# Two graph layers in one kernel: when the second layer's weights, first x, Q and K and the first layer's last norms are worked on

### What does this kernel compute?

```python
# layer 1 (the kernel's layer0): x -> x2
q, k, v = heads8(x @ wq + bq), heads8(x @ wk + bk), heads8(x @ wv + bv)
p = softmax(q @ k.T / sqrt(48) + adj)
x1 = rmsnorm(x + (p @ v) @ wo + bo, alpha1, gamma1)
y = rmsnorm(x1 + silu(x1 @ w1 + b1) @ w2 + b2, alpha2, gamma2)
x2 = layernorm(x + y)
# layer 2 (the kernel's layer1): x2 -> out
q, k, v = heads12(x2 @ Wq.T), heads12(x2 @ Wk.T), heads12(x2 @ Wv.T + bv)
p = softmax(q @ k.T / sqrt(384) + 2 * adj)        # rows that are all zero give 0
out = layernorm(x2 + (p @ v) @ Wo.T + bo)
```

### What does the change do?

Three things move, and three counts of filling matmuls change. The loads of Wq and Wk and of layer 2's first x are issued in step 31 and split at its end; Wv and Wo are loaded and split in step 32. Q and K of layer 2's group 0 (`next_qk`) are computed in step 32, right behind PV of group 31. In step 32 the output projection of group 31 stands one feed-forward pair earlier. The last norms of group 31 stand in VectorE's, ScalarE's and GpSimd's order behind work of layer 2's steps 0 and 1, and its stores behind step 2. The fills of 40 (before step 33) and 80 (in layer 2's step 0) are gone, those of 30 and 45 at the start are 26 and 38.

```diff
-FILL_FIRST, FILL_LAST, FILL_QK, FILL_OUT = 64, 40, 80, (22, 16)
+FILL_PV, FILL_FIRST, FILL_OUT = (26, 38), 64, (22, 16)
...
 # SyncE, layer 1
-            def load_next():
-
-                sp.wait_ge(o_mm, TILES * NG)
-                for i, piece in enumerate(next_pieces[0:3]):
-                    load_piece(sp, piece, next_loaded[i], by_block=True)
+            def load_next(i):
+
+                if i < 2:
+                    sp.wait_ge(s_mm, NG)
+                elif i == 2:
+                    sp.wait_ge(pv_mm, TILES * NG)
+                else:
+                    sp.wait_ge(next_lo, 1)
...
                     load_x(g)
+                if new and not nxt:
+                    load_next(0)
+                    load_next_x()
+                    load_next(1)
+                if back and not new:
+                    load_next(2)
+                    load_next(3)
...
-                if ffn and not new and back:
-                    load_next_x()
-                    load_next()
...
 # TensorE, layer 1
+            def next_qk():
+
+                pe.wait_ge(shared["next_xt_lo"], 1)
+                pe.wait_ge(next_lo, 2)
+                pe.wait_ge(silu_done, FP * (NG - 2))
+                for u in range(3):
+                    if u == 2:
+                        pe.wait_ge(ctx_done, TILES * NG)
+                    for s in range(2):
+                        n, m = divmod(2 * u + s, KT)
+                        for k in range(KT):
+                            r = mm3(A[u][:, s * GROUP:(s + 1) * GROUP],
+                                    [W[("wq", "wk")[n]][j][:, k, m * P:(m + 1) * P] for j in range(2)],
+                                    [xt[j][:, k, :] for j in range(2)], k == 0, k == KT - 1)
+                    r.then_inc(shared["qk_mm"], 1)
+
...
                 ffn2(f, 0, new)
+                if back and not new:
+                    for t in range(TILES):
+                        attn_out(f + 1, t, new)
                 ffn1(f, 3, new, back)
                 ffn2(f, 1)
-                if back:
+                if back and new:
...
                 if new:
                     scores(g)
+                if back and not new:
+                    next_qk()
                 feed_forward(g - 2, new, back)
...
             step(NG, new=False, nxt=False)
-            fill("w1", FILL_LAST)
             step(NG + 1, new=False, nxt=False, back=False)
...
 # ScalarE, layer 1: step 31, then step 32 in its own order
+                if new and not nxt:
+                    high(next_pieces[0], next_loaded[0], 64, next_hi)
+                    next_x()
+                    high(next_pieces[1], next_loaded[1], 64, next_hi)
...
+            def step_last():
+
+                b, f, e = NG - 1, NG - 2, NG - 3
+                for u in range(3):
+                    take_next_q(u)
+                for p in range(2):
+                    hidden(f, p)
+                ctxt_high(b)
+                hidden(f, 2)
+                variance(e)
+                for t in range(TILES):
+                    square(x1, y1_done, ssq1, sq1_done, TILES * b + t + 1, t, ctxt[:, t, :])
+                for p in range(3, 5):
+                    hidden(f, p)
+                high(next_pieces[2], next_loaded[2], 64, next_hi)
+                hidden(f, 5)
+                act.wait_ge(o_mm, TILES * NG)
+                high(next_pieces[3], next_loaded[3], 16 * H1, next_hi)
+                x1t_high(b)
+                mean_square(f)
...
 # VectorE, layer 1, step 31
                 layer_norm(e, g + 1 if new else NG)
+                if new and not nxt:
+                    low(next_pieces[0], next_hi, 1, next_lo)
+                    next_x()
+                    low(next_pieces[1], next_hi, 2, next_lo)
...
 # layer 2, TensorE, then VectorE
-            for u in range(3):
-                qk(0, u)
...
-                if front and not back:
-                    fill(PV_BANK[1], FILL_QK)
...
-            last["vector"][0]()
-            last["vector"][1]()
...
                         find_magnitude(g, t)
                         invert_sum(g, t)
+                if front and not late:
+                    last["vector"][g]()
```

More of the change, by code:

```diff
@@ L47 @@
 SCALE0, SCALE1 = float(DH0) ** -0.5, float(D) ** -0.5
+QK_SCALE = (0.5 * SCALE1) ** 0.5
 N_TURNED = TILES * P // 32
-FILL_FIRST, FILL_LAST, FILL_QK, FILL_OUT = 64, 40, 80, (22, 16)
+FILL_PV, FILL_FIRST, FILL_OUT = (26, 38), 64, (22, 16)
 def head_blocks(heads):
@@ L102, in layer0 @@
         sizes = [("x_bo", TILES * D), ("x_res", TILES * D),
-                 ("q", KT * GROUP), ("k", 4 * GROUP), ("spare", 6 * GROUP), ("v_nat", TILES * 2 * VE),
-                 ("v_rows", GB * VE), ("unused", GB * VE), ("p", TILES * S), ("pt", TILES * S),
+                 ("q", KT * GROUP), ("k", 4 * GROUP), ("unused", GB * VE), ("v_nat", TILES * 2 * VE),
+                 ("v_rows", GB * VE), ("p", TILES * S), ("pt", TILES * S),
                  ("ctx", TILES * D), ("x1", TILES * D), ("x1_b2", TILES * D), ("silu", 2 * 512),
@@ L110, in layer0 @@
         xt_raw, turned_raw = shared["xt_raw"][:], v["ctx"]
+        spare = shared["qk"][:].rearrange("p m n -> p (m n)")
         x_bo, x_res, ctxt, x1, x1_b2, z, blocks = (
@@ L172, in layer0 @@
         WK, WQ, WV, WO = range(KT - 1, KT + 3)
-        next_pieces = [(n, next_w[m], attn_W[n], 0, KT, start["k"] + i * SLOT)
-                       for i, (n, m) in enumerate(zip(("wq", "wk", "wv", "wo"), ("Wq", "Wk", "Wv", "Wo")))]
+        next_pieces = [(n, next_w[n.capitalize()], attn_W[n], 0, KT, at)
+                       for n, at in (("wq", start["k"]), ("wk", None), ("wv", start["v_nat"]), ("wo", start["k"]))]
         N_W1 = F // 512
-        w1_slots = [work[:, start[n]:start[n] + KT * 512].rearrange("p (k c) -> p k c", k=KT) for n in ("x1", "spare")]
+        w1_slots = [ap.rearrange("p (k c) -> p k c", k=KT) for ap in (work[:, start["x1"]:start["x1"] + KT * 512], spare)]
         w1_slots.append(hid_stage[0][:])
@@ L180, in layer0 @@
         w2_slots += [hid_stage[1][:].rearrange("p r c -> p (r c)")[:, i * D:(i + 1) * D] for i in range(4)]
-        w2_slots += [work[:, start[n] + i * D:start[n] + (i + 1) * D] for n, k in (("spare", 4), ("x_res", 2)) for i in range(k)]
+        w2_slots += [ap[:, i * D:(i + 1) * D] for ap, k in ((spare, 4), (v["x_res"], 2)) for i in range(k)]
         spread = v["p"][0:KT, 0:2 * D].rearrange("p (b d) -> p b d", b=2)
@@ L192, in stage @@
             _, _, _, _, k, at = piece
-            return work[:, at:at + k * D].rearrange("p (k c) -> p k c", k=k)
+            ap = spare[:, 0:k * D] if at is None else work[:, at:at + k * D]
+            return ap.rearrange("p (k c) -> p k c", k=k)
         def load_piece(sp, piece, loaded, by_block):
@@ L312, in load_w2 @@
                     sp.dma_start(w2_slots[i], w["w2"][i * P:(i + 1) * P, :]).then_inc(w2_loaded[i // 2], 16)
-            def load_next():
-                sp.wait_ge(o_mm, TILES * NG)
-                for i, piece in enumerate(next_pieces[0:3]):
-                    load_piece(sp, piece, next_loaded[i], by_block=True)
+            def load_next(i):
[5 more added lines that the diff above has]
+                    sp.wait_ge(next_lo, 1)
+                if i < 3:
+                    load_piece(sp, next_pieces[i], next_loaded[i], by_block=True)
+                    return
                 for n in range(H1):
@@ L321, in load_next @@
                     k, j = divmod(n, P // DH1)
-                    sp.dma_start(stage(next_pieces[3])[j * DH1:(j + 1) * DH1, k, :],
-                                 next_w["Wo"][(2 * hp + r) * DH1:(2 * hp + r + 1) * DH1, :]).then_inc(next_loaded[3], 16)
+                    sp.dma_start(stage(next_pieces[i])[j * DH1:(j + 1) * DH1, k, :],
+                                 next_w["Wo"][(2 * hp + r) * DH1:(2 * hp + r + 1) * DH1, :]).then_inc(next_loaded[i], 16)
             def load_next_x():
@@ L352, in step @@
                         store_x1(b, t)
+                if back and not new:
+                    load_x1t(b)
+                if not back:
+                    load_res(f)
                 store_x2(e)
-                if back:
+                if back and new:
                     load_x1t(b)
                 store_x2t(e)
-                if ffn:
+                if back:
                     load_res(f)
-                if ffn and not new and back:
-                    load_next_x()
-                    load_next()
             def begin():
@@ L541, in ffn1 @@
                     pe.wait_ge(w1_lo, p // 2 + 1)
+                if isinstance(f, int) and f == NG - 2 and p < 3:
+                    pe.wait_ge(shared["q_done"], p + 1)
                 if p < 3 and new:
@@ L642, in begin @@
                 scores(1)
-                fill("wq", 30)
+                fill("wq", FILL_PV[0])
                 wait_for_pv(0, True)
@@ L650, in begin @@
                 pe.wait_ge(ctx_done, 2)
-                fill("wq", 45)
```

(78 more changed lines are left out.)

### What does the profiler show before the change?

The page is one execution under the profiler, slowest core; times in us unless marked ns, Lnnn a source line. Parts: engine busy times, 40 slices in busy tenths (PEclk is TensorE's granted clock), DMA queues, the critical chain, the costliest instruction groups (busy, mean ns, idle before and its releaser), DMA issues.

```text
span 1927.4 us, 60766 instructions
## 1 busy us (share of the span) xinstructions
PE 1885.5 (98%) x23481; PEld 1853.4 (96%) x23481; DVE 1279.8 (66%) x2507; ACT 1084.8 (56%) x2366; POOL 496.6 (26%) x615
## 2 busy tenths in 40 slices
PE   7899999999999999999999999999999999999997
PEld 7899999999999999999999999999999999999997
DVE  6566666666666666666666666654577777777775
ACT  4365555655555654556555565544466666666665
POOL 0121113121122121221211312112134444444443
PEclk9899999999999999999999999999999999999999
DMA  7544444444444434444444344445222333333232
GB/s 190 155 113 108 118 133 109 126 119 109 128 117 118 126 110 128 122 112 123 118 111 136 109 124 116 112 119 122 60 79 84 87 89 90 90 90 90 83 89 68
DMA packets 268686, 213.49 MB, mean 111 GB/s; under 512 B 142816, under 2 KB 251104, under 8 KB 268640
## 3 DMA queue, kind: packets, MB, share of 16 engines
q1 hardware_dynamic: 268640, 212.85, 40.2%
HBM read 120.33 MB, written 79.69 MB: 104 GB/s over the span
## 4 chain that ended last, share of the span: by engine, by line
PE 90%; DMA 2%; SPq 2%; DVE 2%; ACT 1%; issue 1%; POOL 0%; ACTq 0%; POOLq 0%; DVEq 0%
PE a_bank L446 30%; PE a_banks L446 29%; PE b_bank L1444 15%; PE b_banks L1444 5%; PE b_banks L1496 2%; PE a_banks L519 2%; PE b_bank L1515 2%; PE b_banks L1488 2%; PE a_bank L499 2%; SPq L263 1%; DMA xt_raw<-in_xT 0%; PE a_bank L578 0%; DMA ctx_turned<-a_work 0%; DMA a_work<-ctx_turned 0%; DMA xt_raw<-x2T 0%
## 5 line engine op out<-in xcount | busy, mean ns | idle before, releaser
L446 PE MATMUL a_bank<-a_x1t_hi,a_w_hi 128*128 128x256 f32 x1152 | 328.2, 285 | 4.1 <-DVE a_x1t_lo L939 4.1
L446 PE MATMUL a_bank<-a_x1t_lo,a_w_hi 128*128 128x256 f32 x1152 | 325.1, 282 | 0.0
L446 PE MATMUL a_bank<-a_x1t_hi,a_w_lo 128*128 128x256 f32 x1152 | 324.9, 282 | 0.0
L757 ACT ACTIVATE a_work<-a_bank,a_b 128x256 f32<-128x256 f32 x384 | 160.3, 469 | 201.5 <-PE a_bank L446 201.1
L446 PE MATMUL a_banks<-a_w_hi,a_hid_hi 128*128 128x384 f32 x768 | 258.7, 337 | 2.1 <-DVE a_hid_lo L954 2.1
L954 DVE TENSOR_TENSOR a_hid_lo<-a_work,a_hid_hi 128x512 fp32r<-128x512 f32 x192 | 130.7, 694 | 192.8 <-ACT a_hid_hi L762 192.8
L446 PE MATMUL a_banks<-a_w_lo,a_hid_hi 128*128 128x384 f32 x768 | 258.7, 337 | 0.0
L446 PE MATMUL a_banks<-a_w_hi,a_hid_lo 128*128 128x384 f32 x768 | 258.6, 337 | 0.0
L446 PEld LDWEIGHTS a_bank<-a_x1t_hi,a_w_hi 128*128 128x128 f32 x1152 | 218.8, 190 | 6.4 <-DVE a_x1t_lo L939 4.4
L446 PEld LDWEIGHTS a_bank<-a_x1t_lo,a_w_hi 128*128 128x128 f32 x1152 | 221.3, 192 | 0.0
L446 PEld LDWEIGHTS a_bank<-a_x1t_hi,a_w_lo 128*128 128x128 f32 x1152 | 218.0, 189 | 0.0
(11 more groups left out here) (177 smaller groups left out, 5628.2 us busy)
## 6 DMA issues: line engine op xcount, KB each, us to landing
a_work<-in_x SPq DMA_DIRECT2D x64, 384.0 KB, 3.2
p_turned<-a_work SPq DMA_DIRECT2D x256, 64.0 KB, 2.2
a_work<-p_turned SPq DMA_DIRECT2D x32, 512.0 KB, 3.2
xt_raw<-in_xT SPq DMA_DIRECT2D x32, 384.0 KB, 3.9
ctx_turned<-a_work SPq DMA_DIRECT2D x256, 48.0 KB, 1.7
a_work<-ctx_turned SPq DMA_DIRECT2D x32, 384.0 KB, 3.4
x_turned<-a_work SPq DMA_DIRECT2D x256, 48.0 KB, 1.7
a_work<-x_turned SPq DMA_DIRECT2D x32, 384.0 KB, 3.8
```

Of the source, the lines that this page charges most:

```text
L446: r = pe.matmul(out, lhs[a], rhs[b], start=first and n == 0, stop=last and n == 2)
L757: r = act.activation(silu[:, p % 2, s * GROUP:(s + 1) * GROUP], A[p % 3][:, s * GROUP:(s + 1) * GROUP], ACT.Silu, bias=b1[:, m:m + 1])
```

### What were the times without the change?

| what | value |
| --- | --- |
| time, median of 3 runs | 1922.04 us (1919.75 to 1927.74) |
| the profiled execution: its own time, its span | 1929.19 us, 1927.4 us |
| TensorE matmul, busy | 1885.5 us (98%) |
| VectorE, ScalarE, GpSimd, busy | 66%, 56%, 26% |
| DMA, mean over the span | 111 GB/s |
| granted TensorE clock, mean | 0.993 |

### What did the forecast say?

The prediction took TensorE to bound the whole kernel: of about 23 us in idle time and unread matmuls, 13 us come back as waits and lower clock, so 10 to 11 us are won: 1911.5 us, between 1904 and 1919 us.

### Did it help?

Run time stayed within half a per cent, down by 0.32%.

The changed kernel takes 1916.6 us (median of 20 runs, 1913.7 to 1921.82), against 1922.64 us of the kernel before in the same session: ratio 0.9968, interval 0.9961 to 0.9976. That is 6 us, or 4.6 to 7.5 us, where 10 to 11 us were predicted. The time lies inside the predicted 1904 to 1919 us; the gain of 0.32% falls in the band within 0.5%, which had 0.39 of the chance against 0.54 for a larger gain. Run once more beside two other kernels it read 0.9959 (0.9947 to 0.9972).

What follows compares the result with a forecast made beforehand.

Steps and rivals of the forecast that it cites:

- TensorE has about 23 us to give back: Between the layers: fills of 9.8 and 5.0 us, waits of 3.8, 2.1 and 0.9, slow matmuls 1.3; about 23 us.
- Fewer fills at the start give nothing: At the kernel's start: shorter fills win no time, since PV there waits for its data.
- About 2.5 us of wait ahead of the early Q and K: Before layer 2's early Q and K: VectorE splits two weights and x only behind its norm, about 2.5 us.
- 2.5 us for the context of group 31 and 1 us for its x1t: Group 31: context begins behind x1t, covered by one feed-forward pair, about 2.5 us of wait; its x1t about 1 us.
- 6 us of wait ahead of the second Q and K, and 1 us of clock: Layer 2's group 1: x loads behind stores of group 30's norm, 6 us idle; lower clock behind it, 1 us.
- The late norms cost nothing further on: Layer 2, behind the second Q and K: the forecast sum put down no wait for the deferred norms.
- slower case: Step 31: loads of 1.6 MB delay turned x1 and context, later stages by 6 us, VectorE's softmax 6 more; 1924 us.

### Why the time fell by 6 us and not by 11

The main cause of the gain: the loads and splits of layer 2's weights and first x left the place between layer 1's last feed-forward part and its norms, together with an earlier projection of group 31 and an earlier load of the residual. With this part alone (Q and K of layer 2's group 0 and the last norms put back to their old places) the kernel took 0.9973 of the time before (0.9964 to 0.9983), 5 us less. The traces show where. Before, the splits of Wv and Wo stood right ahead of the norm of group 30, behind which x of layer 2's group 1 is loaded:

```profile
1362.73 1.36 DVE wv_lo L909
1364.09 1.27 DVE wo_lo L909
1365.36 0.48 DVE a_work L1049 x2
```

With this part alone that norm began 94.2 us after the PV of step 31 (93.4 in the changed kernel) instead of 100.2. Between it and the norm of group 31 another 3.3 us went: VectorE idled 1.8 instead of 7.1 us for the residual, which before was loaded only behind the stores, but 4.8 instead of 2.7 us for group 30's store of x2. How the 5 us split among splits, projection and residual load was not tried.

What kept the largest part of the time on offer, 23 us of fills and waits, from being won: that same x of group 1. Its data had long been ready, but its load stands in SyncE's order behind nine stores of group 30 and a wait for their landing, so TensorE idled 6.6 us ahead of the second Q and K, and whatever else arrived sooner ran into this wait. With this load alone moved ahead of both, the kernel took 0.9928 of the time before (0.9914 to 0.9942), against 0.9968 and 0.9959 of the changed kernel in two sessions: 6 to 8 us more. Against the changed kernel with the start's fills back, 0.9951 in a third session, it is 4 us. The traces give less than the ratios. They are compared over the stretch from PV of step 31 to layer 2's fifth PV, which took 204.6 us before, 195.8 and 198.0 us in two profiles of the changed kernel, and 192.4 us with this load moved: 3.4 to 5.6 us.

This wait was in the prediction. What the prediction lacked, and what keeps 6 us from being the 10 to 11 us forecast, is the price of the late norms: TensorE waited 1.4 and 2.7 us for them in layer 2's first steps, where nothing was put down. The prediction, step by step:

- TensorE has about 23 us to give back, in fills and waits, and the fills are no work to be saved in themselves: right in the main. The 14.8 us of fills and 6.2 us of waits for x1t and for a hidden low part are gone after, and the kernel before without the fills of 40 and 80 between the layers alone took 1.0002 of the time, its wait for the second x growing from 0.9 to 11.0 us. One thing was left out of the 23 us: behind the wait for x1t ahead of step 32, 54 matmuls took 8.02 us, where 54 of the same form take 6.36 us, 1.7 us of lower clock that also went.
- Fewer fills at the start give nothing: right, 0.9964 with them back against 0.9959 without, on one chip.
- About 2.5 us of wait ahead of the early Q and K, since the weights and x are split behind VectorE's norm: right in size, 2.2 us. But the clock behind it wasn't in the sum: granted 0.66 from 1297 to 1302 us, so that 108 matmuls took 14.35 us where twice the 6.36 us of 54 would be 12.7, 1.6 us more.
- 2.5 us for the context of group 31 and 1 us for its x1t: neither came. Q and K cover the way of the context: with them and the norms put back to their old places, a wait of 2.5 us for the context did come. Behind the earlier projection x1t was there in time in every kernel that kept it. In their place a wait for the context of group 30, one step earlier, grew from 0.5 to 1.4 us (1.0 us in a second profile).
- 6 us of wait ahead of the second Q and K, and 1 us of clock: right, 6.6 us, and eighteen matmuls that took 3.69 us instead of 2.12, 1.6 us.
- The late norms cost nothing further on: this is the step that failed. The sum ended at the second Q and K. Behind it the norm of group 31 delays y on VectorE, and TensorE waits 1.4 us for it; its stores and the wait for their landing stand ahead of x of group 4, 2.7 us (1.6 us in a second profile). Both waits are gone when the norms are put back ahead of layer 2's work. From layer 2's first PV to its fifth the changed kernel took 71.8 us (74.3 in the second profile), the one with the norms put back 69.5 and 69.7, the kernel before 67.5: 4.3 us given back (6.8 in the second), of which 2.0 us stay with the norms first. The prediction had delay from the late norms only in its slower case.

With these sizes the sum is 23 - 2.2 - 1.6 - 6.6 - 1.6 - 1.4 - 2.7 = 6.9 us; with the 1.7 us of clock that were overlooked and the 0.9 us at group 30's context it is 7.7 us. Measured were 6.0 us (4.6 to 7.5), and 8.8 and 6.6 us over the stretch in two profiles. That the forecast time still held within its range is in part luck: 3.5 us of waits that never came stand against 4.1 us for the late norms and 2.8 us of clock and wait that were left out or sized too small.

The parts don't add. On top of the 5 us of loads and splits, early Q and K alone bring 4 to 5 us (0.9946 and 0.9952 in two sessions, with the norms ahead of layer 2's work). The late norms alone may bring 3 to 4 us (0.9955, with Q and K behind the last feed-forward part), but this interval, 0.9941 to 0.9968, overlaps that of the loads and splits. Both together bring 1 to 4 us: 0.9968 and 0.9959, and with the start's fills back 0.9951 on the same chip as the 0.9973. The others come from different sessions, so a us or two either way isn't resolved. With both in place TensorE reaches the second Q and K before its x, and the late norms then charge their 4.1 us later. So putting the norms back moves the wait rather than ending it: 9.3 us ahead of the second Q and K instead of 6.7, and 1913.55 against 1914.63 us on one chip. That early Q and K are worth 4 to 5 us with the norms first is mostly the clock. The stretch took 196.1 and 196.6 us with them and 200.9 without; the matmuls' own time in it was 179.5 and 178.4 us against 182.5, and the idle time 16.6 and 18.2 us against 18.4. There were fewer waits with slow matmuls behind them.

The prediction's slower case, in which the loads of 1.6 MB in step 31 hold up the turned x1 and context and shift every later stage by 6 us, didn't come, but its first half can be seen: a store of the turned x1 in step 31 took 3.6 us to land instead of 1.7, beside the weights and x, and x1t's low part began 38.7 instead of 35.7 us after that step's PV. The early Q and K ran over it; with Q and K put back behind the last feed-forward part TensorE waited 6.0 us for that x1t, against 3.8 us before the change.

The slow matmuls behind the waits agree with what the Trainium skill says in "TensorE: Matmul & The Clock Gate", part 1: the array's clock follows how busy TensorE has been, half rate when it was idle, full when it was busy. The trace shows the granted clock at 0.69 from 1363 to 1369.4 us, where it idled, and at 0.69 still from 1369.4 to 1374 us, where it worked again:

```profile
1363.00:1369.40 6.40, 0.00 (x0) 0.00 (x0) 0.99 (x2) 1.82 (x4) 0.00 (x0) 0.69 0.27 74
1369.40:1374.00 4.60, 4.58 (x27) 4.58 (x28) 4.28 (x5) 1.15 (x3) 1.96 (x2) 0.69 0.28 58
```

(Columns: window, length, busy time and count of TensorE, its weight loads, VectorE, ScalarE, GpSimd, granted clock, DMA share, GB/s. Both means lie between the two levels of 0.5 and 1, 1.2 and 2.4 GHz.)

### What carries over to other kernels?

Where several late arrivals share one place, moving work away from it pays only up to the next arrival: look up what each engine waits for there, its DMA queue included, before a second and a third thing is moved. A load whose data has long been ready shouldn't stand behind the newest stores and a wait for their landing; here the place of this one load was worth 4 to 8 us by the ratios, against 6 us for the whole change. And work that is deferred past a seam must be followed until its last effect: it was the stores of the deferred norm, ahead of the load of x of group 4, that took the larger part, 2.7 of 4.1 us.

### What else the runs showed

Layer 1's loop ran at one of two paces in a whole execution, with the same code and a granted clock of 1.00 in both: the 21 steps between two PVs took 853.3 us in the profile of before (40.63 us a step) and 848.8 us in the first of the changed kernel (40.42). The second profile of the changed kernel ran at 40.63, and the kernel before without its two large fills at 40.42, so the pace isn't the change's. Over 28 steps it is 6 us, as much as the whole measured gain, so that one profile of each kernel can show twice the gain, as here, or none. What sets it stays open; the commonest matmuls of the loop (128x256) averaged 281 to 284 ns at the slower pace and 279 to 281 ns at the faster.

The start varied too: from the PV of step 4 to that of step 5 it was 44.7 us in the first profile of the changed kernel, 40.8 us in its second and 44.2 us in the kernel before, so this isn't the change's either.
